# One-hots made tile by tile with a scalar per row, and record copies on GpSimd, in a four-layer graph network

**Profiler page.** The page is one execution under the profiler, slowest core; times in us unless marked ns, Lnnn a source line. Parts: engine busy times, 40 slices in busy tenths (PEclk is TensorE's granted clock), DMA queues, the critical chain, the costliest instruction groups (busy, mean ns, idle before and its releaser), DMA issues.

```text
span 3775.4 us, 97854 instructions
## 1 busy us (share of the span) xinstructions
PE 2442.8 (65%) x29666; PEld 1921.1 (51%) x29666; DVE 2805.8 (74%) x7157; ACT 1425.6 (38%) x4474; POOL 2311.7 (61%) x2254
## 2 busy tenths in 40 slices
PE   5770166666566355555777577878777896555559
PEld 3440055555455245555555466666665554554547
DVE  8988878878799677777788366666654597777776
ACT  6992233333333111110677355555543342111102
POOL 0000166766577777777778677676654597777770
PEclk9995588888765555555899799898887897555559
DMA  6004311111145211111577444444468685111119
GB/s 163 0 0 146 131 23 23 24 23 23 31 157 164 84 26 26 26 26 26 195 262 257 127 100 98 95 102 95 95 80 69 124 279 167 26 26 26 26 25 272
DMA packets 320077, 346.36 MB, mean 92 GB/s; under 512 B 160381, under 2 KB 237328, under 8 KB 319888
## 3 DMA queue, kind: packets, MB, share of 16 engines
q1 hardware_dynamic: 248610, 286.43, 24.3%
q0 software_dynamic: 69120, 58.87, 12.7%
q10 hardware_dynamic: 2286, 0.31, 0.1%
HBM read 208.52 MB, written 149.69 MB: 95 GB/s over the span
## 4 chain that ended last, share of the span: by engine, by line
issue 24%; POOL 22%; DVE 20%; PE 18%; ACT 6%; DMA 5%; DVEq 5%; ACTq 1%; POOLq 0%; SPq 0%
POOL edges_by_src L606 12%; POOL arena L616 8%; DMA arena<-table,arena 4%; DVE arena L1196 3%; ACT arena L700 3%; DVE aggregate L1227 3%; DVEq L1232 3%; PE psum L1563 2%; PE psum L1597 2%; PE psum L1586 2%; DVE arena L1204 2%; PE psum L1579 2%; PE psum L1505 2%; POOL arena L625 2%; DVE arena L1213 2%
## 5 line engine op out<-in xcount | busy, mean ns | idle before, releaser
L616 POOL DMA_INDIRECT arena<-table,arena x1176 | 1133.8, 964 | 868.4 <-ACT arena L795 545.9
L1505 PE MATMUL psum<-arena 128*128 128x64 bf16 x14112 | 772.9, 229 | 529.7 <-DVE arena L1216 529.4
L1505 PEld LDWEIGHTS psum<-arena 128*128 128x128 bf16 x14112 | 687.2, 122 | 636.5 <-issue 521.1
L625 POOL DMA_INDIRECT arena<-table_b,arena x592 | 563.5, 952 | 291.5 <-issue 168.0
L1227 DVE TENSOR_TENSOR aggregate<-aggregate,psum 128x256 f32 x1176 | 491.3, 418 | 80.2 <-PE psum L1505 2.5
L606 POOL DMA_INDIRECT edges_by_src<-meta,position x392 | 452.2, 1153 | 147.8 <-issue 127.2
L1196 DVE TENSOR_SCALAR arena<-col,arena 128x512 bf16<-128x512 f16 x1176 | 378.5, 364 | 141.3 <-issue 95.9
L794 ACT COPY arena<-src_row 128x2 int32 (+1 forms) x588 | 112.0, 190 | 892.8 <-PE psum L1505 876.4
L802 ACT ACTIVATE arena<-psum,minus_big 128x196 bf16<-128x196 f32 x392 | 162.5, 419 | 350.8 <-PE psum L1534 350.8
L1532 PE MATMUL psum<-base_digit,select 98*128 98x196 f16 x784 | 147.5, 289 | 146.3 <-DVE arena L1204 145.7
L1213 DVE TENSOR_TENSOR arena<-arena 128x128 f32<-128x128 f32 x588 | 172.6, 294 | 87.9 <-DMA arena<-table,arena 87.5
(11 more groups left out here) (239 smaller groups left out, 5247.4 us busy)
## 6 DMA issues: line engine op xcount, KB each, us to landing
arena<-x_scratch SPq DMA_DIRECT2D x140, 448.0 KB, 4.1
arena<-table_a SPq DMA_DIRECT2D x592, 96.0 KB
x_scratch<-arena SPq DMA_DIRECT2D x84, 448.0 KB, 2.8
table<-aggregate SPq DMA_DIRECT2D x56, 448.0 KB, 2.5
table<-arena SPq DMA_DIRECT2D x56, 448.0 KB, 2.6
arena<-table,arena POOLq DMA_INDIRECT x1176, 2.5
table_a<-arena SPq DMA_DIRECT2D x28, 672.0 KB, 3.8
table_b<-arena SPq DMA_DIRECT2D x28, 448.0 KB, 4.7
```

Of the source, the lines that this page charges most:

```text
L616: nc.gpsimd.indirect_dma_start(out=e_raw[slot][:, j * D:(j + 1) * D], out_offset=None, in_=table[l][:, :], in_offset=bass.IndirectOffsetOn ...
L625: nc.gpsimd.indirect_dma_start(out=q_b[slot][:, j * D:(j + 1) * D], out_offset=None, in_=table_b[:, :], in_offset=bass.IndirectOffsetOnAxi ...
L1505: last = nc.tensor.matmul(p_win[third[slot]][:, j * WD + b * D:j * WD + (b + 1) * D], e_win[third[slot]][:, j * WP + b * P:j * WP + (b + 1 ...
```

**Starting point.**

| | before |
|---|---|
| median of 3 runs | 3769.08 us |
| the profiled execution's own time | 3777.21 us |
| its span in the trace | 3775.4 us |
| VectorE busy | 2805.8 us (74%) |
| ScalarE busy | 1425.6 us (38%) |
| GpSimd busy | 2311.7 us (61%) |
| set-up's pairs: first to last L952 start | 30.6 to 281.8 us |
| L957, one of them: median | 317 ns |
| bucket stage: first to last L1204 start | 459.2 to 1008.9 us |
| GpSimd busy from 29 to 284 us | 0 us |
| one iota of 128x1 on GpSimd (L576, L577) | 123 ns |

**Computes.**

```python
edge_index = jnp.stack([src, dst])
deg = jnp.maximum(segment_sum(ones(E), dst, N), 1.0)
for layer in (L0_gnn, L1_gnn, L2_gnn, L3_gnn):
    h = jnp.maximum(_layernorm(x), 0.0)
    x = x + layer(h, edge_index, ...)
# L0: degree by destination; L1: degree by source; both: out = segment_sum(h[row] * norm, col)
# L2: an MLP per edge on h[row], h[col], edge_attr, summed by row
# L3: segment_sum(h[src], dst) / deg
```

**Patch.** In the set-up the record copy (`index_load`) moves from ScalarE to GpSimd, where it runs ahead of the gathers; ScalarE's pipeline keeps the signs alone. The four partition one-hots of a pair become four tensor_scalar compares, each with a scalar per row taken from the record. In layer 0's edge stage the two bucket one-hots become two tensor_scalar compares. Their scalars come from the ring slot, into which ScalarE copies the two bucket numbers with one more copy in layer 0, so the compares now also wait for `rows_ready`.

```diff
@@ block.gpsimd
+            def index_load(q, slot, turn):
+                if not (isinstance(q, int) and q < RING):
+                    pool.wait_ge(counted, q - RING + 1)
+                pool.sem_inc(wait_over, 1)
+                nc.gpsimd.tensor_copy(e_meta[slot].rearrange("p (k a b) -> p k a b", k=2, b=4),
+                                      meta_all[:, :, bass.ds(2 * q, 2), :]).then_inc(meta_ready, 1)
+
+            pool.wait_ge(meta_built, 1)
+            pipeline(pool, PAIRS, RING, [(0, index_load)])
@@ block.scalar
-            def index_load(q, slot, turn):
-                wait(act, counted, q - RING + 1)
-                nc.scalar.copy(e_meta[slot].rearrange("p (k a b) -> p k a b", k=2, b=4),
-                               meta_all[:, :, bass.ds(2 * q, 2), :]).then_inc(meta_ready, 1)
...
-            act.wait_ge(meta_built, 1)
-            pipeline(act, PAIRS, RING, [(1, signs), (0, index_load)])
+            pipeline(act, PAIRS, RING, [(0, signs)])
@@ rows
                     nc.scalar.copy(e_int[slot][:, 0:2], index[:, two])
+                    if l == L0:
+                        nc.scalar.copy(e_flt[slot][:, 2:4], meta[1][:, two, 1])
@@ one_hots
-                nc.vector.tensor_tensor(
-                    hot[third[slot]][:, 0:4 * P].rearrange("p (a b) -> p a b", b=P),
-                    col16[:, 0:P].unsqueeze(1).to_broadcast([P, 4, P]),
-                    e_meta[slot].rearrange("p (a f) -> p a f", f=4)[:, :, 2:3].to_broadcast([P, 4, P]), ALU.is_equal)
+                for a in range(4):
+                    nc.vector.tensor_scalar(hot[third[slot]][:, a * P:(a + 1) * P], col16[:, 0:P],
+                                            e_meta[slot][:, 4 * a + 2:4 * a + 3], None, ALU.is_equal)
@@ bucket_hots
+                    dve.wait_ge(rows_ready, rows_before[L0] + q + 1)
                     if not (isinstance(q, int) and q < 2):
                         dve.wait_ge(ranked, q - 1)
-                    nc.vector.tensor_tensor(e_grp[third[slot]].rearrange("p (j g) -> p j g", j=2),
-                                            col16[:, 0:BUCKETS].unsqueeze(1).to_broadcast([P, 2, BUCKETS]),
-                                            meta[1][:, bass.ds(2 * q, 2), 1:2].to_broadcast([P, 2, BUCKETS]),
-                                            ALU.is_equal).then_inc(group_hot, 1)
+                    for j in range(2):
+                        last = nc.vector.tensor_scalar(e_grp[third[slot]][:, j * BUCKETS:(j + 1) * BUCKETS],
+                                                       col16[:, 0:BUCKETS], e_flt[slot][:, 2 + j:3 + j], None,
+                                                       ALU.is_equal)
+                    last.then_inc(group_hot, 1)
```

**Forecast.** The prediction took ScalarE to bound the set-up before the change and VectorE after it, and VectorE to bound the bucket stage. Savings of 20 and 22 us gave 3769 - 20 - 22 = 3727 us, range 3700 to 3755.

**After the run.** Run time went down by 0.84%.

The changed kernel takes 3736.57 us (median of 4 runs, 3733.23 to 3742.76); the kernel before took 3768.99 us in the same comparison (4 runs). The ratio is 0.9916, 95% interval 0.9900 to 0.9931: 32 us less. The profiled execution took 3735.6 us, its span is 3733.8 us. Single executions scatter: in a later comparison 16 runs of the kernel before lay between 3754.9 and 3778.8 us. Stage lengths within a trace repeat better, so small terms are read from stages.

A forecast was written before the change was run, and what follows sets the result against it.

The forecast's parts named there:

- 20 us from the set-up: Set-up: with the copy on GpSimd, a pair takes about 1.15 us against 1.26, saving about 20 us over 196 pairs.
- 22 us from the bucket stage: Bucket stage: two compares hold VectorE about 0.37 us against 0.48, saving 0.11 us a pair, 22 us.
- no gain in themselves: Set-up: four small compares hold VectorE 0.66 us instead of the tensor_tensor's 0.61.
- VectorE then becomes the limit: Set-up: once the copy leaves ScalarE, VectorE sets the pace, at about 1.15 us a pair.
- The forecast's 1.15 us: Set-up: VectorE's estimated turn per pair after the change, against 1.26 us before.
- leave room for this: Bucket stage: GpSimd's two gathers, about 2.5 us a pair against 2.8 us of stage, allow the 22 us saving.
- The strongest way to the slower side: Set-up: GpSimd copies at 1.5 us make it 294 us instead of 254, time about 3787 us; slower overall 0.09.

**Why the prediction was right, and where a step of it was off.**

The forecast was 3727 us, between 3700 and 3755, as 20 us from the set-up and 22 us from the bucket stage; measured were 3736.6 us, 32 us less than before. The direction was right, and the time lies in the range.

**The main cause of the gain is the set-up's record copy leaving ScalarE: 18 of the 32 us.** ScalarE's turn was 1.26 us of signs and copy with a pause of only 0.03 us, and the set-up's pairs took 251.2 us. With the copy on GpSimd they take 233.0 us, both with the four compares and, when the one tensor_tensor was put back, without them (232.4 us). The compares alone, with the copy left on ScalarE, left the set-up at 251.5 us and the time at 3770 us. The forecast said that the compares are no gain in themselves, and that held: four take 0.65 us, the tensor_tensor 0.61.

**The step "VectorE then becomes the limit" of the set-up was wrong, though the size came out nearly right** (20 us forecast, 18 measured). The new limit is a loop of two buffers, which each hold the one-hots and the signs of a pair, and it closes through ScalarE and TensorE. Either engine may begin a pair only when TensorE has finished the pair before last. In the changed kernel, on average over pairs 30 to 180, ScalarE's two signs take 1.139 us, TensorE's first matmul starts 0.144 us after them, the pair's matmuls take 1.006 us, and ScalarE begins the next pair but one 0.089 us later: 2.378 us for two pairs, 1.189 us each, which is the measured turn there. The forecast's 1.15 us left these waits out.

VectorE's way round the same loop is almost as long. It makes a pair in 1.204 us and begins the next but one 0.101 us after the matmuls. With the 0.057 us from its last compare to the matmul that a run with one buffer more for both engines showed, that is about 2.37 us for two pairs (an estimate). With the tensor_tensor put back, this way shortens to an estimated 2.31 us, or 1.16 us a pair; the turn stayed at 1.187 us, since ScalarE's way stayed. With that buffer a pair took 1.117 us and the set-up 217.8 us, and only there does VectorE set the pace.

That 18 lies near 20 is in part luck. A shorter turn gave 13 us, since 1.26 us became 1.19 and not 1.15. Another 5 us came from a place that the forecast did not count: before, every seventh pair took 1.43 us, and in the changed kernel none does.

**The bucket stage's 22 us were over-sized.** The compares' time on VectorE was estimated rightly (0.18 us each; 0.181 measured), and the forecast gain of 0.11 us a pair exists: with the gathers taken off GpSimd the stage went from 546.9 us with the tensor_tensor to 518.5 us with the compares, 28 us. With the gathers it went from 549.7 to 540.5 us, 9 us in these two traces and 14 us on average over all traces with and without the compares; the bucket part alone brought 15 us of time (3752.4 against 3767.8 us). The step that failed is that the gathers "leave room for this". They do in their sum (2.5 us a pair against 2.8), but not at each moment. The changed kernel's stage is 22 us longer than the same stage without gathers; with the tensor_tensor the gathers cost 3 to 8 us, by two traces. Added up over VectorE's starts in the two traces, the 22 us are:

- 14 us of late starts, nearly all right behind a compare: a compare that falls into the last part of a GpSimd gather is held until just after the gather ends. In the changed kernel 206 of 784 compares were longer than usual; the large ones, about 0.1 us each, started 0.4 to 0.7 us after a gather of 0.94 us. The tensor_tensor that was replaced hardly stretched (557 to 595 ns in all 196 cases), though 80 of them started 0.4 to 0.5 or 0.6 to 0.7 us after a gather; none of these was more than 2 ns over the median.
- 8 us of waits for gathered rows: VectorE, now faster between two turn starts, catches up with the gathers (7.8 us in 12 places, against 1.9 us in 3 before).

The turn starts cost the same in both traces. The Trainium skill's page "SBUF — State Buffer", section "Who interferes with whom", says that a VectorE instruction in a 2-port mode, which a tensor_scalar can take, and a GpSimd instruction hold each other up, whichever issues first keeping the ports for its whole length. The trace agrees that the compares are held, but not on the whole length: the 195 compares that started in a gather's first 0.4 us were not stretched, and the measurement decides here. Which mode the compares ran in, no run shows.

**The strongest way to the slower side**, GpSimd copies that fall behind a busy VectorE at 1.5 us each, did not come: a copy took 187 to 248 ns, and GpSimd waited 189 us for TensorE. No row stood behind the 1.5 us.

Of the 32 us, the two stages account for 27 in the traces of before and after, and for 32 with the bucket stage's average of 14; the difference is within what single executions differ by.

**What to carry to other kernels.**

When an engine is freed, look for the loop that closes next, and not only for the next busiest engine: here two buffers, through ScalarE's signs and TensorE, set the new turn, and one more buffer was worth nearly as much again (15 us of set-up). Where an engine waits for two others, look at which distance stays the same from pair to pair: 143 to 145 ns behind the signs, but 61 to 79 ns behind the compares, told that the signs came last. Splitting a one-hot into scalar compares pays where the compare's own rate carries it (two of 196 columns, 0.36 us against 0.48), and not where four fixed costs eat it (four of 128, 0.65 us against 0.61). Before counting a VectorE gain in full, look at what GpSimd does in the same stage: the gain was 28 us with GpSimd idle and 9 to 18 us beside its gathers.

**What the runs showed of the hardware.**

Behind a scalar compare on 16-bit columns the next one starts after 163 ns at 128 columns, 181 at 196, 231 at 392 and 263 at 512. By these I estimate about 0.26 ns a column and a fixed 130 ns.

Such a compare is held up by a GpSimd gather of 0.94 us markedly (84 to 127 ns on average) if it starts about 0.4 to 0.7 us after the gather's start. The held ones end some 30 to 170 ns after the gather does: those of 196 columns 30 to 90 ns, those of 512 columns 110 to 170. A smaller stretch, 38 ns at most, fell on 39 compares that started just ahead of a gather.

GpSimd's small copies (0.2 us) beside back-to-back compares stretched neither by much: 248 ns at most for a copy, and 277 ns at most for a 128-column compare, where it was 257 with the copies on ScalarE.

TensorE's first matmul started 143 to 146 ns after the end of ScalarE's last sign where it followed the signs (the kernel before, the changed one, and the changed one with the tensor_tensor put back), and 56 to 58 ns after the end of VectorE's last compare where it followed that (the changed kernel with one buffer more).
